# Slot-order expert outputs with gathers in attention, a rotated VectorE expert loop, and a 32 KB descriptor scratch

## The chip, the cores and the metric

One Trainium2 chip, one of its cores. The metric is device microseconds of one execution; the kernel before was run three times (534.05 to 536.91 us, median 535.9 us).

## The reference, cut to what matters

A "macaron" layer over 8 sequences of 256 tokens of width 128: half a mixture-of-experts block (here **f1**), attention, and half a mixture-of-experts block again (**f2**), each with a residual.

```python
x = x + 0.5 * ffn(layernorm(x))       # f1
x = x + attention(layernorm(x))       # 8 sequences, causal, 8 differential heads
x = x + 0.5 * ffn(layernorm(x))       # f2, same weights

def ffn(x):                           # 2048 tokens, 8 experts, top 2
    probs, idx = top_k(softmax(x @ Wr + br), 2);  probs /= probs.sum()
    h = LN(relu(x @ W1[e] + b1[e])) * g1 + be1    # 128 -> 512
    y = LN(relu(h @ W2[e] + b2[e])) * g2 + be2    # 512 -> 128
    return sum over the two chosen e of probs[e] * y[e]
```

## The kernel before, in words

Each expert block computes only the chosen (token, expert) rows. The routing phase sorts the 4096 rows by expert into 39 slot tiles of 128 rows (each expert padded to whole tiles); the tiles are worked on in 20 pairs, pair p being tiles 2p and 2p+1 (the last pair has one tile). All five engines run their own hand-written program; the order of the work is fixed by it, and engines meet at semaphores.

**The expert loop, by engine**, for pair n:
- GpSimd (`moe_gpsimd`, L302) gathers the token rows of a tile from `xn_scratch` in device memory into one of four buffers `xg` with an indirect DMA (L308), and scatters the finished rows of a tile from `yo` into `y_scratch`, in token order, with an indirect DMA (L315). Per pair it waits until TensorE has turned pair p+2 (`xTp`), issues the two gathers for pair p+4, waits for ScalarE's `yf`, and issues the two stores of pair p-1. Its program is unrolled.
- TensorE (`body` in `moe_tensor`) turns the hidden rows of pair n (L595), turns the gathered rows of pair n+2 (L578), multiplies pair n+1 by W1 (L586) and pair n by W2 (L604, 16 matmuls into bank 7).
- ScalarE copies the turned hidden rows out (L451), then the turned inputs (L422), takes the roots for the two norms (L433, L437), applies the first relu (L429) and writes `yo` (L444).
- VectorE takes the statistics of the hidden rows (`stats1`: L795 BATCH_NORM_STATS2, then L800 the aggregate that gives `mv1`), then `y_part` (L807 reciprocal, L810 bank 7 into `yy`, which frees the bank) and `y_norm`.

Pairs 2 to 15 run in a hardware loop of two pairs an iteration on TensorE, ScalarE and VectorE; pairs 0, 1 and 16 to 19 are unrolled. At the head of each iteration TensorE and VectorE read the expert numbers of the coming tiles into registers (`experts`, L48). On VectorE this read stands between the aggregates of `stats1` at the end of one iteration and `y_part` at the head of the next.

**From f1 into attention.** SyncE's queue (`moe_sync`, L284) waits for all scatters (`yst0`, `yst1`) and loads the token-order rows into `yk`, one DMA per sequence, eight in all (L296). VectorE adds the weighted rows of sequences 0 and 1 to `xs` itself (`early_combine`, L1259); GpSimd does the others during attention (`combine`). TensorE runs 47 matmuls on constants meanwhile (`keep_warm`, L1092).

**Attention** is a pipeline of 11 turns; in turn t sequence t is normalised and projected, t-1 gets its scores and row maxima, t-2 its exponentials and values, t-3 its output. VectorE's turn 0 is: statistics of sequence 0, `norm(0)` once GpSimd has given the reciprocal root (L953), `early_combine(1)`, and then `split(0, 0)` (L1291) on the projections that ScalarE has copied. GpSimd's turn t: the root for sequence t (L953), `combine(t+1)`, the root for the output norm of t-3 (L959).

After f2, SyncE loads `yk` again and VectorE and TensorE combine the rows.

Of the kernel before, what the change touches and what calls it, by code (L numbers as in the profile page):

```python
# [14 lines left out]
BF16 = mybir.dt.bfloat16  # L15
# [27 lines left out]
YBASE = TOPK * TT  # L43

# [34 lines left out]
def build(nc, x, Wq, Wk, Wv, Wo, lq1, lk1, lq2, lk2, Wr, br, W1, b1, g1, be1, W2, b2, g2, be2, out, stages=("f1", "at", "f2")):  # L79
    with ExitStack() as ctx:  # L80
# [79 lines left out]
        posi = sb("posi", [P, TOPK * TT], I32)  # L160
        hi_i = sb("hi_i", [P, TOPK * TT], I32)
# [4 lines left out]
        oh_hi = sb("oh_hi", [P, 2, 40, TOPK * TT], BF16)  # L166
# [28 lines left out]
        yk = sb("yk", [P, TT, TOPK, DIM])  # L195
# [50 lines left out]
        oTs = sb("oTs", [P, 2, 2, 2 * P])  # L246
# [6 lines left out]
        mpart = sb("mpart", [P, 2, P], BF16)  # L253
        prob = early[:].rearrange("p (g s e) -> p g s e", g=HEADS, s=2)
# [3 lines left out]
        osq = sb("osq", [P, 2, HEADS, VD])  # L258
# [18 lines left out]
        LOADED = [(0, 0), (4 * 16, 4 * 16, 0, 0)]  # L277

        def loads(b, last):

            ring = [sems[k][n] for k in (("f1", "f2") if last else ("f1",)) for n in ("yld0", "yld1")]
            return ring[b % len(ring)], LOADED[last][b % len(ring)] + 16 * (b // len(ring) + 1)

        def moe_sync(sp, S, first, last):  # L284
# [3 lines left out]

            sp.wait_ge(S["yst0"], 16 * PAIRS)
            sp.wait_ge(S["yst1"], 16 * (SLOT_TILES - PAIRS))  # L290
            rows_y = y_dram[YBASE:YBASE + TOPK * TOK, :].rearrange("(p a) d -> p a d", p=P)
            for b in range(BATCH):
                loaded, full = loads(b, last)
                if full > LOADED[last][b % len(LOADED[last])] + 16:
                    sp.wait_ge(loaded, full - 16)
                sp.dma_start(yk[:, 2 * b:2 * b + 2].rearrange("p t k d -> p (t k) d"), rows_y[:, 4 * b:4 * b + 4, :]).then_inc(loaded, 16)  # L296
            if last:
                for b in range(BATCH):
                    sp.wait_ge(S["comb"], COMBINED[b])
                    sp.dma_start(out[b].rearrange("(u p) d -> p u d", p=P), xs[:, 2 * b:2 * b + 2, :]).then_inc(s_out, 16)  # L300

        def moe_gpsimd(pool, S, first):  # L302
# [64 lines left out]
        def moe_scalar(act, S, first):  # L367
            if first:
                act.activation(spad[:], eps_c[:], ACT.Sqrt)
# [313 lines left out]
        def moe_vector(dve, S, step, first):  # L683
# [48 lines left out]
            step(dve.tensor_scalar(hi_i[:], posi[:], 7, None, ALU.arith_shift_right))  # L732
# [37 lines left out]
            step(dve.scalar_tensor_tensor(dest_f[:], slot_f[:], 0.0, spare[:], ALU.is_equal, ALU.mult))  # L770
            dve.tensor_tensor(dest_u[:], dest_f[:], slot_f[:], ALU.add).then_inc(S["dest"], 1)
# [18 lines left out]
            def stats1(m, u, k=2):  # L790
# [5 lines left out]
                last.then_inc(S["bn"], 1)  # L796
                dve.wait_ge(S["bn"], m + 1)
# [39 lines left out]
            def body(n, u, es=None, kh=2):  # L837
# [16 lines left out]
            for n in range(PAIRS - 4, PAIRS):  # L854
                body(n, n % 2, e[2 * (n - PAIRS + 4):2 * (n - PAIRS + 4) + 2], kh=left[n + 1])
# [12 lines left out]
        diag = early[:, 0:2 * TT * P].rearrange("p (t k e) -> p t k e", k=TOPK, e=P)  # L868

        def gate_diagonals(eng, tiles):  # L870

            eng.wait_ge(sems["f2"]["gsum"], 1)
            for t in tiles:
                for k in range(TOPK):
                    g = gate[:, k, t:t + 1]
                    if eng is nc.scalar:
                        last = eng.activation(diag[:, t, k, :], ident[:], ACT.Copy, scale=g)
                    else:
                        last = eng.tensor_scalar(diag[:, t, k, :], ident[:], g, None, ALU.mult)
            last.then_inc(s_diag, 1)  # L880

        def combine_tensor(pe, S):
            pe.wait_ge(s_diag, 2)
            for b in PE_BATCHES:
                pe.wait_ge(*loads(b, True))
                for t in (2 * b, 2 * b + 1):
                    for k in range(TOPK):
                        last = pe.matmul(bank[BE2_BANKS[t // 4]][:, (t % 4) * DIM:(t % 4 + 1) * DIM], diag[:, t, k, :], yk[:, t, k, :],
# [3 lines left out]
        def combine_vector(dve, S):  # L892

            def weigh_rows(b, done):
                dve.wait_ge(*loads(b, True))
# [726 lines left out]
```

## Time and profile before

| | us |
|---|---|
| runs (three) | 535.9, 534.05, 536.91; median 535.9 |
| the profiled execution, its own time | 536.99 |
| its span, first to last instruction | 535.2 |
| mean granted TensorE clock | 0.936 |
| f1, from the first gather to the last `yo` | 41.5 to 177.0 |
| attention, from the first early combine to f2's routing | 183.0 to 356 |
| f2, from its first gather to its last scatter | 385.9 to 519.7 |

The profiled execution is one run of the program; the span leaves about 1.8 us of its time outside. A line of the trace reads: start, duration (us), engine, line of the kernel, operation, what is written from what, count, and in square brackets the time for which the engine sat idle before it and what released it. "PEld" is the weight load of a matmul, "remote" a releaser that the trace could not name, "issue" a wait for nothing that it shows.

### The profile page before, as it was taken

Reading aid. Unit: us, or ns where it says so; the run is one execution under the profiler, and the core shown is the slowest. Engines: PE = TensorE matmul, PEld = TensorE weight load, DVE = VectorE, ACT = ScalarE, POOL = GpSimd, SP = SyncE. Lnnn points to the kernel's source line nnn. Section 1 sums busy time; section 2 is a strip of 40 time slices with the busy share of each in tenths; the row PEclk is TensorE's granted clock in tenths of the full one; section 3 lists DMA queues with packets and bytes.
Section 4 is the critical chain, followed back from the end, with each engine's and each line's share of the span. In section 5 each row is a group of like instructions: output and inputs, shape, how many; then the busy total and the mean of one; then the engine's idle time right before and its main releaser. Section 6 shows DMA issues by size and latency. Waiting matters only on the chain.

```text
span 535.2 us, 11947 instructions
## 1 busy us (share of the span) xinstructions
PE 454.1 (85%) x3780; PEld 306.1 (57%) x3781; DVE 356.4 (67%) x1243; ACT 291.7 (54%) x587; POOL 227.5 (43%) x282
## 2 busy tenths in 40 slices
PE   8999887888898986988988898677989797887986
PEld 7563655756675444555555554454546666665654
DVE  5676565566677557787887775666817666666774
ACT  2294855545565255877778785651045364555640
POOL 8654475566644222044144022120155665566340
PEclk9798999798899997999999997996799798899999
DMA  8901011111110320000000000001011111112117
GB/s 253 288 2 29 29 46 39 39 44 39 39 34 31 104 70 2 2 2 1 4 0 0 0 2 1 1 2 80 5 42 35 45 39 39 39 43 40 25 36 235
DMA packets 13733, 24.19 MB, mean 45 GB/s; under 512 B 3465, under 2 KB 6209, under 8 KB 13442
## 3 DMA queue, kind: packets, MB, share of 16 engines
q1 hardware_dynamic: 8306, 12.93, 7.7%
q0 software_dynamic: 5392, 10.80, 7.2%
q8 instruction: 21, 0.34, 0.3%
q14 instruction: 14, 0.11, 0.1%
HBM read 15.43 MB, written 8.26 MB: 44 GB/s over the span
## 4 chain that ended last, share of the span: by engine, by line
PE 36%; DVE 19%; ACT 15%; issue 12%; another core or an unknown queue 6%; DMA 4%; POOL 4%; DVEq 2%; ACTq 0%; SPq 0%; POOLq 0%
PE bank L604 5%; DVE mx L1317 4%; DVE st L795 4%; ACT wide L429 3%; PE bank L595 3%; ACT early L986 2%; PE bank L1452 2%; DMA yk<-y_scratch 2%; PE bank L554 2%; PE bank L1101 2%; PE bank L511 2%; PE bank L1162 2%; ACT hT L451 2%; PE bank L1144 2%
## 5 line engine op out<-in xcount | busy, mean ns | idle before, releaser
L604 PEld LDWEIGHTS bank<-w2c,hT 128*128 128x128 f32 x624 | 80.5, 206 | 58.4 <-issue 58.4
L604 PE MATMUL bank<-w2c,hT 128*128 x624 | 85.6, 295 | 32.9 <-ACT hT L451 27.0
L308 POOL DMA_INDIRECT xg<-xn_scratch,slot_u x78 | 75.7, 970 | 88.4 <-DVE slot_u L759 39.9
L315 POOL DMA_INDIRECT y_scratch<-yo,dest_u x78 | 77.1, 988 | 69.8 <-ACT yo L444 53.3
L451 ACT COPY hT<-bank 128x1024 f32<-128x1024 f32 (+1 forms) x40 | 39.6, 989 | 66.6 <-remote 39.9
L586 PE MATMUL bank<-w1s,xT 128*128 x156 | 74.0, 596 | 0.5 <-ACT xT L422 0.5
L1317 DVE TENSOR_REDUCE mx<-bank 128x4 f32<-128x1024 f32 (+1 forms) x48 | 58.4, 1221 | 18.7 <-PE bank L1132 18.6
L795 DVE BATCH_NORM_STATS2 st<-wide 128x6 f32<-128x512 f32 x78 | 50.3, 685 | 25.1 <-ACT wide L429 12.9
L986 ACT ACTIVATE early<-bank 128x768 f32<-128x768 f32 x64 | 51.8, 812 | 23.7 <-PE bank L1152 23.1
L595 PE MATMUL bank<-ident,wide 128*128 128x128 f32 x312 | 46.1, 295 | 5.3 <-issue 2.8
L595 PEld LDWEIGHTS bank<-ident,wide 128*128 128x128 f32 x312 | 38.5, 153 | 11.4 <-issue 7.8
L810 DVE SCALAR_TENSOR_TENSOR yy<-bank,r,b2p 128x128 f32<-128x128 f32 x78 | 25.2, 351 | 29.2 <-remote 19.3
L429 ACT ACTIVATE wide<-bank 128x1024 f32<-128x1024 f32 (+1 forms) x40 | 39.4, 986 | 5.8 <-PE bank L586 4.5
L953 POOL TENSOR_TENSOR ars<-ave,neg_half 128x2 f32<-128x2 f32 x8 | 5.6, 702 | 77.2 <-DVE ave L1276 77.2
L586 PEld LDWEIGHTS bank<-w1s,xT 128*128 128x128 f32 x156 | 27.2, 195 | 19.4 <-issue 19.4
L959 POOL TENSOR_TENSOR orr<-oms,neg_half 128x16 f32<-128x16 f32 x7 | 20.3, 2906 | 39.3 <-DVE oms L1352 39.3
L978 ACT COPY wide<-bank 128x1024 bf16<-128x1024 bf16 x32 | 32.2, 1012 | 6.0 <-PE bank L1101 5.8
L437 ACT ACTIVATE sd<-mv,eps_c 128x2 f32<-128x2 f32 (+1 forms) x40 | 11.8, 295 | 34.7 <-DVE mv L821 21.5
L1144 PE MATMUL bank<-mxT,sel 64*128 64x384 bf16 x128 | 22.0, 340 | 9.9 <-ACT early L986 8.3
L511 PE MATMUL bank<-iota_rep,ones 128*128 128x512 bf16 x114 | 30.0, 419 | 0.0
L444 ACT ACTIVATE yo<-yz,r 128x128 f32<-128x128 f32 x78 | 27.0, 393 | 3.9 <-DVE yz L833 3.2
L833 DVE SCALAR_TENSOR_TENSOR yz<-yy,mv,g2b 128x128 f32<-128x128 f32 x78 | 24.1, 349 | 0.0
(288 smaller groups left out, 860.8 us busy)
## 6 DMA issues: line engine op xcount, KB each, us to landing
yk<-y_scratch SPq DMA_DIRECT2D x16, 256.0 KB, 3.2
w1s<-in_L_ffn_W_dram SPq DMA_DIRECT2D x1, 2048.0 KB, 9.4
xn_scratch<-xn SPq DMA_DIRECT2D x2, 1024.0 KB, 4.9
xg<-xn_scratch,slot_u POOLq DMA_INDIRECT x78
y_scratch<-yo,dest_u POOLq DMA_INDIRECT x78
out_dram<-xs SPq DMA_DIRECT2D x8, 128.0 KB, 2.3
g2b<-in_L_ffn_g_dram POOLq DMA_DIRECT2D x1, 512.0 KB, 5.5
early<-in_L_attn_Wq_dram SPq DMA_DIRECT2D x1, 64.0 KB, 15.5
```

Of the source, the lines that this page charges most:

```text
L308: pool.indirect_dma_start(out=xg[:, u, :], out_offset=None, in_=xn_dram, in_offset=bass.IndirectOffsetOnAxis(ap=slot_u[:, n:n + 1], axis=0 ...
L315: pool.indirect_dma_start(out=y_dram, out_offset=bass.IndirectOffsetOnAxis(ap=dest_u[:, 2 * p + j:2 * p + j + 1], axis=0), in_=yo[:, p % 2 ...
L429: act.activation(hh[:, u, 0:k, :], banks[:, 1 + 2 * u:1 + 2 * u + k, :], ACT.Relu).then_inc(S["relu"], 1)
L451: act.copy(hT[:, u, 0:k, :], banks[:, 5:5 + k, :]).then_inc(S["hTc"], 1)
L511: pe.matmul(bank[bk][:], ones16[:], iota_rep[:, 0:64, :].rearrange("p a b -> p (a b)"), start=True, stop=True)
L586: last = pe.matmul(bank[1 + 2 * u + j][:], xT[:, u, j, :], w1s[:, bass.ds(e * FF, FF)], start=True, stop=True)
L595: last = pe.transpose(bank[5 + j][:, c * P:c * P + P], hh[:, u, j, c * P:(c + 1) * P], ident[:])
L604: last = pe.matmul(bank[7][:, j * DIM:(j + 1) * DIM], hT[:, u, j, c * P:(c + 1) * P], w2c[:, bass.ds(e * (FC * DIM) + c * DIM, DIM)], star ...
L795: last = dve.bn_stats(st1[:, u, j, :], hh[:, u, j, :])
L986: act.activation(prob[:, g], quad[:, low:low + 2, 0:3 * P], ACT.Exp).then_inc(A["prob"], 1)
L1144: pe.matmul(o, sel[r:r + 64, g:g + 1].to_broadcast([64, P]), mxT[r:r + 64, :], start=True, stop=False)
L1317: dve.tensor_reduce(mx[:, c:c + 2 * per].rearrange("p (a q) -> p q a", q=2), quad[:, low:low + 2, :].rearrange("p q (a e) -> p q a e", a=p ...
```

## The change

Three parts, made together.

1. The program is built with a scratch of 32 KB a partition for the descriptors of GpSimd's DMAs, where it had the builder's default (the call named no size). To make room in SBUF, `yk` (16 tiles) becomes the ring `yk4` (8 tiles, four sequences), `oh_hi`, `oTs` and `osq` share one tensor, and f2's rows go to the second half of `early`.
2. In f1 the finished tiles are stored in slot order by SyncE's queue, one plain DMA per pair, instead of GpSimd's two scatters. In attention GpSimd gathers the rows of each sequence with four indirect DMAs (two tiles, two choices) at the positions `posi`: sequence 0 as soon as all stores have landed, sequence 1 behind the first root (turn 0), and sequence t+2 at the end of turn t. `early_combine` and `combine` wait for these. f1's two operations for the scatter's positions fall away; f2 still scatters as before. The matmuls on constants ahead of attention become 59.
3. VectorE's loop is rotated: the aggregates of pair n (`moments1`) move from the end of one `body` to the head of the next, so that the read of the expert numbers stands between BATCH_NORM_STATS2 and the aggregates.

```diff
+YRING = 4
...
-        posi = sb("posi", [P, TOPK * TT], I32)
+        posi = sb("posi", [P, TOPK * TT], U32)
...
-        oh_hi = sb("oh_hi", [P, 2, 40, TOPK * TT], BF16)
+        turned_o = sb("turned_o", [P, 2 * 2 * 2 * P + 2 * DIM])
+        oh_hi = turned_o[:].bitcast(BF16).rearrange("p (s e a) -> p s e a", s=2, e=40)
...
-        yk = sb("yk", [P, TT, TOPK, DIM])
+        yk4 = sb("yk4", [P, 2 * YRING, TOPK, DIM])
...
+        ROWS = 16 * 2 * TOPK
...
+            if first:
+                for p in range(PAIRS):
+                    k = min(2, SLOT_TILES - 2 * p)
+                    sp.wait_ge(S["yf"], p + 1)
+                    sp.dma_start(y_dram[2 * p * P:(2 * p + k) * P, :].rearrange("(j p) d -> p j d", p=P), yo[:, p % 2, 0:k, :]
+                                 ).then_inc(S[f"yst{p % 2}"], 16)
+                return
...
+            if first:
+                for p in range(PAIRS - 4):
+                    pool.wait_ge(S["xTp"], p + 3)
+                    for j in tiles[p + 4]:
+                        gather(2 * p + 8 + j, 2 * (p % 2) + j)
+                return
             pool.wait_ge(S["dest"], 1)
...
-                    act.wait_ge(S[f"yst{u}"], (m - u) * 16)
+                    act.wait_ge(S[f"yst{u}"], (m - u) * (8 if first else 16))
...
-            step(dve.scalar_tensor_tensor(dest_f[:], slot_f[:], 0.0, spare[:], ALU.is_equal, ALU.mult))
-            dve.tensor_tensor(dest_u[:], dest_f[:], slot_f[:], ALU.add).then_inc(S["dest"], 1)
+            if not first:
+                step(dve.scalar_tensor_tensor(dest_f[:], slot_f[:], 0.0, spare[:], ALU.is_equal, ALU.mult))
+                dve.tensor_tensor(dest_u[:], dest_f[:], slot_f[:], ALU.add).then_inc(S["dest"], 1)
...
                     last = dve.bn_stats(st1[:, u, j, :], hh[:, u, j, :])
                 last.then_inc(S["bn"], 1)
+
+            def moments1(m, u, k=2):
                 dve.wait_ge(S["bn"], m + 1)
                 dve.memset(hold[:, 0:1], 0.0)
...
-            def body(n, u, es=None, kh=2):
+            def body(n, u, es=None, k=2, kh=2):
+                moments1(n, u, k)
                 if es is not None:
                     y_part(n - 1, 1 - u, es)
                     y_norm(n - 1, 1 - u, es)
...
+            def rows(b):
+
+                if b >= 2:
+                    pool.wait_ge(S[f"yld{b % 2}"], b // 2 * ROWS)
+                if b >= YRING:
+                    pool.wait_ge(S["comb"], b - YRING + 1)
+                for t in (2 * b, 2 * b + 1):
+                    for k in range(TOPK):
+                        c = k * TT + t
+                        pool.indirect_dma_start(out=yk4[:, t % (2 * YRING), k, :], out_offset=None, in_=y_dram[0:SLOT_TILES * P, :],
+                                                in_offset=bass.IndirectOffsetOnAxis(ap=posi[:, c:c + 1], axis=0)
+                                                ).then_inc(S[f"yld{b % 2}"], 16)
...
-            def turn(t, par):
+            pool.wait_ge(S["yst0"], 8 * PAIRS)
+            pool.wait_ge(S["yst1"], 8 * PAIRS)
+            rows(0)
+            for t in range(BATCH + 3):
                 A_, B_, C_, D_ = stages_of(t)
                 if A_:
 
                     pool.wait_ge(A["var"], t + 1)
                     pool.tensor_tensor(ars[:], ave[:], neg_half[:, 0:2], ALU.pow).then_inc(A["rs"], 1)
-                if A_ and not (isinstance(t, int) and t in (0, BATCH - 1)):
+                if t == 0:
+                    rows(1)
+                if A_ and t not in (0, BATCH - 1):
                     pool.wait_ge(A["xn"], t + 1)
-                    combine(t + 1, 1 - par)
-                if D_ and not (isinstance(t, int) and t == BATCH + 2):
+                    combine(t + 1)
+                if D_ and t != BATCH + 2:
                     pool.wait_ge(A["msq"], t - 2)
                     pool.tensor_tensor(orr[:], oms[:], neg_half[:, 0:2 * HEADS], ALU.pow).then_inc(A["rms"], 1)
+                if t + 2 < BATCH:
+                    rows(t + 2)
...
-            keep_warm(47)
+            keep_warm(59)
...
-                dve.wait_ge(*loads(b, False))
+                dve.wait_ge(sems["f1"][f"yld{b}"], ROWS)
...
-    nc = _bacc.Bacc("TRN2", target_bir_lowering=False, num_devices=1)
+    nc = _bacc.Bacc("TRN2", target_bir_lowering=False, num_devices=1, dynamic_dma_scratch_size=32768)
```

## Rows read from the trace of the kernel before

**Rows 1.** windows, f1 and f2: length; busy PE, PEld, DVE, ACT, POOL; clock, DMA, GB/s

```profile
69.74:157.82 88.08, 73.66 (x420) 56.53 (x421) 56.25 (x238) 46.77 (x98) 53.42 (x55) 0.92 0.15 40
410.25:499.30 89.05, 74.03 (x421) 56.57 (x421) 57.26 (x238) 46.77 (x98) 53.46 (x55) 0.92 0.15 40
```

**Rows 2.** timeline of TensorE, f1: W2 matmuls of pairs 7 to 10

```profile
103.25 1.95 PE L604 MATMUL bank<-w2c,hT 128*128 x16
...
108.56 2.05 PE L604 MATMUL bank<-w2c,hT 128*128 x16 [0.56 <-DVE yy L810]
...
113.47 1.95 PE L604 MATMUL bank<-w2c,hT 128*128 x16
...
121.62 1.62 PE L604 MATMUL bank<-w2c,hT 128*128 x8 [3.04 <-ACT hT L451]
```

**Rows 3.** timeline of all engines, pair 10: the hold

```profile
115.58 1.06 PE L595 MATMUL bank<-ident,wide 128*128 128x128 f32 x8 [0.17 <-ACT wide L429]
...
116.48 0.38 PE L578 MATMUL bank<-ident,xg 128*128 128x128 f32 x2
...
120.38 1.01 ACT L451 COPY hT<-bank 128x1024 f32<-128x1024 f32 x1 [4.24 <-remote]
...
120.45 0.63 DVE L810 SCALAR_TENSOR_TENSOR yy<-bank,r,b2p 128x128 f32<-128x128 f32 x2 [2.21 <-remote]
...
120.59 0.98 POOL L308 DMA_INDIRECT xg<-xn_scratch,slot_u  x1 [1.59 <-remote]
```

**Rows 4.** waits, whole span: total us, times, longest

```profile
ACT hT L451 <- remote: 39.9, 10, 4.3
```

**Rows 5.** waits in f1's loop alone (the first stretch of rows 1)

```profile
ACT hT L451 <- remote: 19.7, 5, 4.2
```

**Rows 6.** timeline of GpSimd ahead of that hold: first and last of a run of six

```profile
111.57 1.00 POOL L315 DMA_INDIRECT y_scratch<-yo,dest_u  x1 [1.41 <-ACT yo L444]
...
118.02 0.98 POOL L315 DMA_INDIRECT y_scratch<-yo,dest_u  x1 [0.30 <-issue]
```

**Rows 7.** timeline, start of f2: first and eighth of eight gathers, last turned tile

```profile
385.90 1.11 POOL L308 DMA_INDIRECT xg<-xn_scratch,slot_u  x1 [34.21 <-DVE slot_u L759]
...
392.30 0.33 PE L635 MATMUL bank<-ident,xg 128*128 128x128 f32 x1
...
394.82 0.94 POOL L308 DMA_INDIRECT xg<-xn_scratch,slot_u  x1 [0.30 <-issue]
```

**Rows 8.** timeline of VectorE at an iteration's end without a hold

```profile
104.50 1.29 DVE L795 BATCH_NORM_STATS2 st<-wide 128x6 f32<-128x512 f32 x2 [0.89 <-issue]
...
105.93 0.15 DVE L800 BATCH_NORM_AGGREGATE mv<-st 128x2 f32<-128x6 f32 x1
...
107.04 0.17 DVE L807 RECIPROCAL r<-sd 128x2 f32<-128x2 f32 x1 [0.97 <-issue]
```

**Rows 9.** timeline, from f1's last output to attention's first split

```profile
176.58 0.40 ACT L444 ACTIVATE yo<-yz,r 128x128 f32<-128x128 f32 x1 [0.52 <-DVE yz L833]
...
182.99 1.14 DVE L1259 SCALAR_TENSOR_TENSOR xs<-yk,gate,xs 128x128 f32<-128x128 f32 x4 [4.06 <-DMA yk<-y_scratch]
...
185.23 0.74 POOL L953 TENSOR_TENSOR ars<-ave,neg_half 128x2 f32<-128x2 f32 x1 [6.56 <-DVE ave L1276]
...
186.52 1.13 DVE L1259 SCALAR_TENSOR_TENSOR xs<-yk,gate,xs 128x128 f32<-128x128 f32 x4
...
189.56 0.43 DVE L1291 TENSOR_SCALAR hT<-hT 128x512 f32<-128x512 f32 x1 [1.91 <-ACT hT L1040]
```

**Rows 10.** the eight output stores of SyncE's queue: issue to landing

```profile
DMA to landing us min/median/max: 1.8/2.3/3.8
```

**Rows 11.** timeline of GpSimd: the roots of turn 1 and of a middle turn of attention

```profile
194.78 0.70 POOL L953 TENSOR_TENSOR ars<-ave,neg_half 128x2 f32<-128x2 f32 x1 [8.82 <-DVE ave L1276]
...
245.95 0.70 POOL L953 TENSOR_TENSOR ars<-ave,neg_half 128x2 f32<-128x2 f32 x1 [9.35 <-DVE ave L1276]
```

**Rows 12.** windows: TensorE's clock after the hold (columns as in rows 1)

```profile
123.00:124.00 1.00, 1.00 (x7) 1.00 (x6) 0.90 (x3) 0.95 (x3) 0.00 (x0) 0.50 0.20 66
```

More of the change, by code:

```diff
@@ L274, in build, with loads, moe_sync @@
         NMASK = 18
[L277 to L284, printed above, removed]
+        ROWS = 16 * 2 * TOPK
+        def loads(b):
+            ring = (sems["f2"]["yld0"], sems["f2"]["yld1"], sems["f1"]["dest"], s_ld_w2)
+            return ring[b % 4], 16 * (b // 4 + 1) + (16 if b % 4 == 3 else 0)
+        def moe_sync(sp, S, first):
             sp.wait_ge(S["xn"], TT)
             sp.dma_start(xn_dram.rearrange("(p t) d -> p t d", p=P), xn[:]).then_inc(S["xnst"], 16)
+            if first:
[5 more added lines that the diff above has]
+                return
             sp.wait_ge(S["yst0"], 16 * PAIRS)
@@ L292, in moe_sync @@
             for b in range(BATCH):
-                loaded, full = loads(b, last)
-                if full > LOADED[last][b % len(LOADED[last])] + 16:
+                loaded, full = loads(b)
+                if b >= 4:
                     sp.wait_ge(loaded, full - 16)
[L296 to L300, printed above, removed]
+                sp.dma_start(yk_last[:, 2 * b:2 * b + 2].rearrange("p t k d -> p (t k) d"), rows_y[:, 4 * b:4 * b + 4, :]).then_inc(loaded, 16)
+            for b in range(BATCH):
+                sp.wait_ge(S["comb"], COMBINED[b])
+                sp.dma_start(out[b].rearrange("(u p) d -> p u d", p=P), xs[:, 2 * b:2 * b + 2, :]).then_inc(s_out, 16)
         def moe_gpsimd(pool, S, first):
@@ L867, in build, with diag_at @@
         COMBINED = (4, 8, 9, 9, 13, 17, 18, 18)
-        diag = early[:, 0:2 * TT * P].rearrange("p (t k e) -> p t k e", k=TOPK, e=P)
+        def diag_at(t):
+            return t // 8 * 4 + t % 4
         def gate_diagonals(eng, tiles):
@@ L884, in combine_tensor @@
             for b in PE_BATCHES:
-                pe.wait_ge(*loads(b, True))
+                pe.wait_ge(*loads(b))
                 for t in (2 * b, 2 * b + 1):
                     for k in range(TOPK):
-                        last = pe.matmul(bank[BE2_BANKS[t // 4]][:, (t % 4) * DIM:(t % 4 + 1) * DIM], diag[:, t, k, :], yk[:, t, k, :],
+                        last = pe.matmul(bank[BE2_BANKS[t // 4]][:, (t % 4) * DIM:(t % 4 + 1) * DIM], diag8[:, diag_at(t), k, :], yk_last[:, t, k, :],
                                          start=False, stop=(k == TOPK - 1), skip_group_check=True)
@@ L965, in turn @@
                     pool.tensor_tensor(rstd[:, 0:TT - 4], sdev[:, 0:TT - 4], neg_half[:, 0:TT - 4], ALU.pow).then_inc(F["sd"], 1)
-            turns(pool, turn)
         def att_scalar(act):
-            act.activation(spad[:], eps_c[:], ACT.Exp)
+            act.activation(spad, eps_c[:], ACT.Exp)
             def turn(t, par):
```

49 lines of the change are left out of this document (25 added, 24 removed).

## The prediction

> **What bounds the kernel now.** I read the windows first, then the timeline of TensorE, then the waits. Each expert block spends most of its time in 14 like pairs: 88.08 us from pair 2's W2 matmuls to pair 16's in f1, 89.05 us in f2 [rows 1]. That is 6.29 and 6.36 us a pair, with TensorE busy for 74 of 88 us, and so no engine is full. The timeline of f1 shows why [rows 2]: from pair 8 to pair 9, inside an iteration of the loop, 4.91 us pass; from 7 to 8, across an iteration's end, 5.31 us; from 9 to 10, also across an end, 8.15 us.
>
> The long one is a hold. TensorE ends turning pair 10's hidden rows at 116.64 and its inputs at 116.86, but three engines that wait for what TensorE has done go on together only at 120.38, 120.45 and 120.59, each released by something "remote" [rows 3]. One late engine can't make this; it is as if TensorE's signals came 3 to 4 us late. There are ten such waits in the span and five of them in f1's loop [rows 4, 5], so f2 has the other five. What goes before is on GpSimd [rows 6]: six indirect DMAs without a pause longer than 0.30 us, two scatters, two gathers, two scatters, from 111.57 to 119.00. A DMA takes about 0.98 + 0.30 = 1.28 us there, so that four a pair need 5.1 us, more than the 4.91 us of an undisturbed pair: GpSimd falls behind, and the waits for it are made up in such runs. Gathers alone do not show it: in f2's start eight come one behind the other from 385.90 to 395.76, and TensorE works through its tiles beside them [rows 7].
>
> **The change, part by part.**
>
> *Stores of f1 to SyncE's queue.* 39 scatters leave GpSimd, which keeps 39 gathers: 2 x 1.28 = 2.6 us a pair under 4.91, and no run of more than two. SyncE's queue, idle there before, issues 20 stores behind `yf`; nothing in f1 is queued behind them, and `yo` is written again two pairs later, 9.8 us on, against 2.3 us for such a store to land (1.8 to 3.8) [rows 10]. What a mix of plain stores and gathers does is not in the trace. Bounds: the hold goes wholly (nearest: gathers alone, rows 7), or stays wholly. I take the first, since both the run of six and the scatters are gone. The pairs then go at the undisturbed pace: 7 x (4.91 + 5.31) = 71.5 us for 88.1, **-16.5 us**. The five holds are 3.3 us each in this sum.
>
> Of this part the Trainium skill speaks against the gain ("DMA: Bandwidth & Descriptors", "Issuing engines are not separate DMA queues"): DMAs from the SyncE, ScalarE and GpSimd queues all end on the same 16 DMA engines, and another issuer saves only the issuing time. By that rule alone the traffic of f1 is what it was, and the hold would stay if it came from the traffic. Rows 6 and 7 point to the issuing instead; the case is the second rival below.
>
> *The rotated loop.* At an iteration's end VectorE runs BATCH_NORM_STATS2 until 105.79, the aggregates until 106.08, and then sits for 0.97 us before the reciprocal, while it branches and reads the expert numbers [rows 8]. Put between statistics and aggregates, this work of the sequencer can run under the second statistics (half of 1.29 us). I take half of the 0.97 us, 0.45, as gained; bounds are 0, if the read waits for the statistics, and 0.9. The aggregates come up to 0.5 us later; ScalarE's root behind them first waits for its copies (1.01 us and more from L451), which covers it. The gain counts only where there is no hold, as otherwise VectorE waits 2.2 us for bank 7 right after [rows 3]: 8 ends in f1 (**-3.6 us**), and 3 of 8 in f2 (**-1.4 us**).
>
> *The gathers ahead of attention.* Before, 6.0 us lie between the end of f1's last `yo` (176.98) and the first early combine (182.99) [rows 9]. After: a store must land, 2.3 us [rows 10]; GpSimd, which waits for it, starts 0.3 us later; and four gathers take 6.4 us from the first one's start until the last tile can be read (385.90 to 392.30) [rows 7]. That makes 9.0: **+3.0 us** on the path. The 12 more constant matmuls lie in this wait.
>
> Behind it is a second wait, which I think costs more. Sequence 1's gathers stand behind sequence 0's root on GpSimd, which ends at 185.97, and VectorE's `early_combine(1)` stands ahead of `split(0, 0)`. Before, its rows had long been loaded: it ran at 186.52, and VectorE was even 1.91 us early for the split at 189.56 [rows 9]. After, the rows are there 0.3 + 6.4 us behind the root, at 192.67 on the old clock, and the combine takes 1.13 us: the split starts at 193.8 for 189.56, **+4.2 us**. Behind the split are ScalarE's casts, the pieces and TensorE's turns, all of the first turn, and nothing else is ready. TensorE's 18 constant matmuls of that turn end where they did, so that it rests 4.2 us more than before; after the 3.04 us ahead of L604 in the hold [rows 2] it ran at a granted clock of 0.50, its lower level of 1.2 GHz [rows 12]. With pieces of 0.4 us on the path I take **+1.0 us**; bounds 0 and 2.
>
> *Later gathers.* Per turn four, 5.1 us, at the end of GpSimd's turn. In a middle turn it idles 9.35 us before the next root [rows 11], so they are hidden, with 4 us to spare; if that cover failed, the roots and everything in VectorE's `norm` would be late by the rest. In turn 0 eight go in a row, 10.3 us from the root; the next root was wanted 8.8 us after it [rows 11], and now 4.2 us later still. Sequences 4 to 7 wait for `comb` of a sequence four earlier, done turns before.
>
> *The rest at nothing.* f1's two short operations for the positions fall away on VectorE where it next waits for ScalarE and TensorE; the new addresses and types change no instruction's shape. The scratch: GpSimd's DMAs take 0.94 to 1.00 us each, with a constant 0.30 us between, also in the middle of runs [rows 6, 7]; no wait for room is to be seen, so the larger one gains nothing. Bounds: 0, or f2's holds (third rival).
>
> **The sum** against the profiled execution: -16.5 - 3.6 - 1.4 + 3.0 + 4.2 + 1.0 = -13.3 us; 536.99 - 13.3 = 523.7. The median of the runs stands 1.1 us under that execution, so 522.6 us.
>
> **The rivals.**
> 1. *The read does not overlap* (the rotation doesn't do what it says): the 5.0 us are not gained, 527.6. For it: the trace shows no such read under running statistics. Against: TensorE reads the same numbers at the head of the iteration, and the first matmul behind them waits only 0.17 us, for ScalarE [rows 3].
> 2. *The hold stays in f1*, on the other side: the DMA engines still carry stores and gathers mixed, and if TensorE's signals are late for that, the 16.5 us stay, the rotation gains only at f1's three free ends (2.2 us less), and attention's start still costs 8.2: 522.6 + 16.5 + 2.2 = 541.3 us. For it: holds appear only where scatters and gathers are mixed. Against: no run of six is left. It decides where four of the five holds stay: 522.6 + 4 x 3.75 = 537.6, no change; with fewer it is faster.
> 3. *The scratch frees f2 too*: if the hold is a shortage of descriptor room, f2's pairs go at GpSimd's own 4 x 1.28 = 5.14 us, 72 for 89 us: 505.6 us. For it: the holds come with the fourth to sixth DMA of a run. Against: GpSimd itself never waits for room, and eight gathers in a row pass.
>
> **How the numbers follow.** Forecast 0.62; rival 1, with the gathers somewhat dearer, 0.08; rival 3, 0.16; four holds left, 0.04; rival 2, 0.10. A difference under 0.5% is about what a measurement of this kernel can't tell from none. So faster 0.86, same 0.04, slower 0.10. The range goes down to rival 3, 505, and up to rival 1 with 1.5 us more for each of the two waits for gathers, 531; it leaves out 0.14.
>
> **What would show it.** Right: in f1 no "remote" wait of L451, pairs of about 4.9 us and ends under 5.0; f2's stretch near 89 us with its holds; the first early combine 9 us behind the last `yo`, and a wait of some 6 us ahead of the second. Wrong: holds in f1; f2 well under 85 us; GpSimd's roots late behind gathers; a VectorE idle of 0.9 us now between statistics and aggregates.

## The result and the profile after

541.13 us against 534.83 us, medians of 13 runs each (538.61 to 549.02, and 533.47 to 538.53): ratio 1.0119, 95% interval 1.0088 to 1.0149. The change made the kernel **slower by 1.2%**; the forecast was 522.6, faster by 2.5%. The profiled execution took 536.04 us (span 534.2). It lies below all 13 runs. Against the profile of e3 below, the same code but for the scratch, the first pairs start early in it (the third pair's W2 at 64.7 us, 68.0 in e3; in the other runs at 65.9 to 69.5) and its third turn of attention is short (19.89 us, 23.09 in e3). So I read it stage by stage.

The windows of the expert stages, from the W2 matmuls of pair 2 to those of pair 16, as in [rows 1] (length; busy PE, PEld, DVE, ACT, POOL; clock, DMA share, GB/s):

```profile
64.73:134.18 69.45, 67.80 (x421) 50.47 (x422) 55.16 (x239) 47.12 (x99) 23.85 (x26) 1.00 0.20 51
409.35:498.95 89.60, 75.72 (x422) 59.72 (x422) 56.19 (x240) 46.61 (x98) 54.06 (x56) 0.89 0.15 41
```

f1 lost 18.63 us; TensorE is busy for 67.8 of its 69.45 us, at the full clock. f2 is as it was. The waits of the whole span, to be read beside [rows 4]:

```profile
ACT hT L467 <- remote: 23.2, 6, 4.0
...
ACT early L1026 <- remote: 13.3, 3, 4.5
DVE xs L1299 <- DMA yk<-y_scratch,posi: 12.7, 2, 6.7
DVE mx L1357 <- remote: 12.0, 4, 3.5
```

The six holds of `hT` are all in f2. New are the lines of L1026 and L1357: ScalarE's exponentials and VectorE's row maxima, in attention. The kernel before has no such line there. The timeline from f1's last output on answers to [rows 9]:

```profile
152.75 0.40 ACT L460 ACTIVATE yo<-yz,r 128x128 f32<-128x128 f32 x1 [0.52 <-DVE yz L852]
...
161.82 1.14 DVE L1299 SCALAR_TENSOR_TENSOR xs<-yk,gate,xs 128x128 f32<-128x128 f32 x4 [6.72 <-DMA yk<-y_scratch,posi]
...
164.06 0.74 POOL L990 TENSOR_TENSOR ars<-ave,neg_half 128x2 f32<-128x2 f32 x1 [3.94 <-DVE ave L1316]
...
171.44 1.14 DVE L1299 SCALAR_TENSOR_TENSOR xs<-yk,gate,xs 128x128 f32<-128x128 f32 x4 [5.95 <-DMA yk<-y_scratch,posi]
...
172.50 0.42 DVE L1331 TENSOR_SCALAR hT<-hT 128x512 f32<-128x512 f32 x1
```

From the last output's end to the first early combine 8.67 us pass (before 6.01); from the first root (164.06) to the first split 8.44 (before 4.33). Then attention loses more at every turn. Windows of attention by turn, from one root of the statistics to the next, the third to the sixth; first the kernel before, then the changed one:

```profile
209.57:227.24 17.67, 15.56 (x245) 9.73 (x244) 12.15 (x27) 14.06 (x24) 3.60 (x7) 0.96 0.01 2
227.24:245.95 18.71, 16.51 (x256) 10.50 (x255) 15.46 (x35) 14.55 (x26) 6.63 (x8) 1.00 0.01 2
245.95:265.44 19.49, 17.41 (x265) 11.38 (x264) 15.33 (x35) 15.25 (x26) 6.61 (x9) 1.00 0.01 3
265.44:283.47 18.03, 15.84 (x250) 9.85 (x248) 15.46 (x35) 14.10 (x25) 6.61 (x8) 1.00 0.00 0
```

```profile
194.21:214.10 19.89, 15.33 (x245) 9.49 (x244) 12.16 (x27) 14.07 (x24) 7.48 (x12) 0.99 0.06 15
214.10:236.71 22.61, 17.88 (x240) 10.93 (x239) 15.60 (x35) 13.77 (x24) 10.88 (x13) 0.85 0.05 13
236.71:260.98 24.27, 19.55 (x266) 12.65 (x266) 15.57 (x35) 15.28 (x26) 10.64 (x13) 0.86 0.05 13
260.98:284.26 23.28, 18.65 (x248) 11.67 (x245) 15.58 (x35) 14.42 (x25) 10.62 (x12) 0.85 0.05 12
```

VectorE and ScalarE do the same work in the same time; the turns are 2.2, 3.9, 4.8 and 5.3 us longer, and in the last three TensorE's granted clock falls from 1.00 to 0.85. Over all seven steps from the first root (164.06) to the last (304.04) it is 139.98 us against 117.01 (185.23 to 302.24): **23 us lost** behind the 18.6 that f1 gave. That the span of this execution is no longer than before (534.2 us, 535.2) is due to 5.0 us less ahead of f1's window and 2.7 less between the last root and f2's. What happens inside a turn, in the timeline of the fifth:

```profile
247.23 1.20 POOL L961 DMA_INDIRECT yk<-y_scratch,posi  x1 [0.18 <-issue]
...
248.73 0.95 POOL L961 DMA_INDIRECT yk<-y_scratch,posi  x1 [0.30 <-issue]
...
249.37 0.22 PE L1192 MATMUL bank<-wide 48*128 48x128 bf16 x2
...
249.71 0.51 PE L1172 MATMUL bank<-wide 48*128 48x128 bf16 x2
249.99 0.94 POOL L961 DMA_INDIRECT yk<-y_scratch,posi  x1 [0.30 <-issue]
...
251.24 0.94 POOL L961 DMA_INDIRECT yk<-y_scratch,posi  x1 [0.30 <-issue]
252.93 0.81 ACT L1026 ACTIVATE early<-bank 128x768 f32<-128x768 f32 x1 [4.41 <-remote]
253.06 1.23 DVE L1357 TENSOR_REDUCE mx<-bank 128x4 f32<-128x1024 f32 x1 [3.42 <-remote]
...
253.80 0.50 PE L1184 MATMUL bank<-mxT,sel 64*128 64x384 bf16 x2 [3.21 <-ACT early L1026]
```

TensorE ended the scores of both kinds at 249.6 and 250.2, but ScalarE and VectorE go on only at 252.93 and 253.06, behind the last of four gathers. It is the hold of [rows 3] in another stage; and L1184, which took 0.34 us ahead of it (at 246.55 and 248.97), takes 0.50 behind it, where the granted clock is 0.50 (253.8 to 254.8).

The semaphore records of this trace show whose signals are late. Of TensorE's 447 updates 38 come 1 to 4.5 us after the end of the instruction that makes them, none of these in f1's window; of the 1398 updates by VectorE, ScalarE and GpSimd none does before the program's last instruction.

### The profile page after: what moved, and what is told of

Same layout as the page of the kernel before. It is cut to its first block, busy times and chain, and to the rows that moved or that the text cites. A ratio compares the mean times of both kernels' runs of the same rounds, so it can differ in the third digit from the quotient of the medians.

```text
span 534.2 us, 11930 instructions
## 1 busy us (share of the span) xinstructions
PE 454.8 (85%) x3792; PEld 308.4 (58%) x3793; DVE 354.8 (66%) x1241; ACT 292.3 (55%) x587; POOL 219.8 (41%) x275
## 4 chain that ended last, share of the span: by engine, by line
PE 30%; DVE 24%; ACT 17%; issue 12%; another core or an unknown queue 7%; DMA 4%; DVEq 2%; POOL 2%; ACTq 0%; SPq 0%; POOLq 0%
ACT wide L445 5%; DVE st L812 5%; DVE mx L1357 3%; ACT wide L1018 2%; ACT early L1026 2%; PE bank L620 2%; PE bank L1141 2%; DVE yy L829 2%; DVE st L835 2%; PE bank L602 2%; PE bank L527 2%; PE bank L570 2%; DVE yy L833 2%; PE bank L1202 2%
## 5 line engine op out<-in xcount | busy, mean ns | idle before, releaser
L620 PE MATMUL bank<-w2c,hT 128*128 x624 | 84.1, 292 | 17.5 <-ACT hT L467 15.5
L1357 DVE TENSOR_REDUCE mx<-bank 128x4 f32<-128x1024 f32 (+1 forms) x48 | 58.6, 1222 | 29.8 <-PE bank L1172 17.7
L1026 ACT ACTIVATE early<-bank 128x768 f32<-128x768 f32 x64 | 51.8, 812 | 36.6 <-PE bank L1192 23.0
L325 POOL DMA_INDIRECT y_scratch<-yo,dest_u x39 | 38.5, 988 | 33.2 <-ACT yo L460 25.6
L611 PE MATMUL bank<-ident,wide 128*128 128x128 f32 x312 | 44.3, 287 | 5.1 <-ACT wide L445 3.3
L961 POOL DMA_INDIRECT yk<-y_scratch,posi x32 | 31.9, 998 | 35.3 <-DMA y_scratch<-yo 26.7
L829 DVE SCALAR_TENSOR_TENSOR yy<-bank,r,b2p 128x128 f32<-128x128 f32 x78 | 24.7, 351 | 28.7 <-remote 18.6
L611 PEld LDWEIGHTS bank<-ident,wide 128*128 128x128 f32 x312 | 36.5, 148 | 11.5 <-ACT wide L445 6.0
L1184 PE MATMUL bank<-mxT,sel 64*128 64x384 bf16 x128 | 22.5, 349 | 18.0 <-ACT early L1026 16.2
```

The lines of the kernel that those rows point to most:

```text
L325: pool.indirect_dma_start(out=y_dram, out_offset=bass.IndirectOffsetOnAxis(ap=dest_u[:, 2 * p + j:2 * p + j + 1], axis=0), in_=yo[:, p % 2 ...
L611: last = pe.transpose(bank[5 + j][:, c * P:c * P + P], hh[:, u, j, c * P:(c + 1) * P], ident[:])
L620: last = pe.matmul(bank[7][:, j * DIM:(j + 1) * DIM], hT[:, u, j, c * P:(c + 1) * P], w2c[:, bass.ds(e * (FC * DIM) + c * DIM, DIM)], star ...
L1026: act.activation(prob[:, g], quad[:, low:low + 2, 0:3 * P], ACT.Exp).then_inc(A["prob"], 1)
L1357: dve.tensor_reduce(mx[:, c:c + 2 * per].rearrange("p (a q) -> p q a", q=2), quad[:, low:low + 2, :].rearrange("p q (a e) -> p q a e", a=p ...
```

## The experiments

Theory: runs of GpSimd's gathers and scatters, one straight behind the other, hold back TensorE's signals. Ratios are to the kernel before on the same chip, five rounds each, with the 95% interval.

**Whose transfers?** Attention's rows as plain transfers, from SyncE and from GpSimd:

```diff
 # e1, SyncE
+sp.dma_start(yk4[:, 2 * (b % YRING) + j // 2, j % 2, :], y_dram[n * P:(n + 1) * P, :]).then_inc(...)
 # e5, GpSimd, at the gathers' place
-pool.indirect_dma_start(out=yk4[...], in_=y_dram[0:SLOT_TILES * P, :], in_offset=...)
+pool.dma_start(yk4[...], y_dram[n * P:(n + 1) * P, :])
```

> Left out: the sorting of attention's rows. SyncE loads the same number of 128-row tiles of the scratch (32, one transfer each) in slot order, so each batch gets rows of other tokens; GpSimd issues no transfer in attention, and everything else is as in the changed kernel. Theory (held signals): the runs of four gathers that GpSimd issues one straight after the other hold TensorE's signals back. With no such run no wait of ScalarE's exponentials or VectorE's row maxima is put down to a remote releaser (13.3 and 12.0 us in the changed kernel), the steps from the second batch's root to the last come back from 126.3 us to about 108, and the two waits of VectorE for the first rows (12.7 us together) shrink to about 5: 541 less 18 to 25, so 516 to 523 us, 0.965 to 0.978 of the kernel before. Rival (traffic): it is the 32 more transfers beside attention that slow it, whoever issues them; then the steps stay near 126 us and the time falls by no more than the 6 us at the entry, to 535 or above (1.00).

> Left out: the sorting of attention's rows. GpSimd issues the same four transfers of 128 rows a batch, at the same places and one straight after the other, but as plain transfers of a tile in slot order, without a list of row numbers. Theory A (any run of transfers from GpSimd's own queue holds TensorE's signals): the remote waits of ScalarE's exponentials and VectorE's row maxima stay above 15 us together, and the time stays at 1.00 to 1.02 of the kernel before. Theory B (only those with a list of row numbers do): the remote waits vanish and the time falls to 0.965 to 0.985. Both leave the wait at the entry about as it is.

Both leave out the sorting, so the rows are those of other tokens. e1: 518.81 us, 0.9657 [0.9622, 0.9693]. No remote wait in attention; the third to sixth steps are 17.51, 18.58, 19.24 and 18.14 us. The traffic is there, the loss is not. e5: 520.78 us, 0.9700 [0.9661, 0.9738], again without a remote wait, although its timeline has GpSimd issue four in 2.23 us, faster than any gather:

```profile
221.69 2.23 POOL L961 DMA_DIRECT2D yk<-y_scratch  x4
```

From the first root to the last, e5's 28 transfers are 897 packets and 1.84 MB, the changed kernel's 28 gathers 896 packets and 1.84 MB, on the same queue of the profile (q0): neither the traffic nor the queue makes the difference. So theory B: it takes transfers with a list of row numbers.

**How long a run, how long a pause?** The 32 gathers two and two (e2), eight in a row (e6), four with an addition on GpSimd between them (e9; expected to take 0.71 us, it took 0.62 to 0.64 in the lines below), and one at a time (e8; e7 is e2 with one VectorE step moved, below):

```diff
 # e2: two ahead of GpSimd's combine, two behind its root
+if 0 < t and t + 2 < BATCH: rows(t + 2, 0)
 # e6
-if t + 2 < BATCH: rows(t + 2)
+if t + 2 < BATCH and t % 2 == 0: rows(t + 2); rows(t + 3)
 # e9: between two gathers of a run
+pool.tensor_tensor(yo[:, 0], ident..., ident..., ALU.add).then_inc(s_pause, 1)
 # e8: one ahead of the combine, three behind the root
+rows(t + 2, (1, 2, 3), (None, None, (A["prob"], t * 8 - 10), (A["prob"], t * 8 - 8)))
```

> The 32 gathers are all there, but from the second turn on a batch's four are issued as two and two, with GpSimd's combine and its root for the outputs between them. Theory (held signals): a run of two with a pause behind it holds nothing, as the changed kernel's first expert stage shows (pairs of 4.73 to 5.13 us with two gathers each); the remote waits in attention go but for the eight gathers in a row in the first turn, and the time falls by 12 to 18 us to 523 to 529 (0.978 to 0.989 of the kernel before). Rival (count): each gather costs its share wherever it stands, and the time stays within 3 us of 541 (1.007 to 1.017). Rival (worse): the pair ahead of the combine makes combine and root late by 2.5 us in each of six turns, and with the holds still there the time goes to 545 or above.

> The 32 gathers are all there, but in the turns from the first on two batches' eight are issued in a row in every second turn, so two runs of eight (third and fifth turn) stand for the five runs of four. Theory (a hold lasts from early in the run to its end): each hold grows by the four more gathers at 1.25 us, from about 4.4 to 9 or 10 us, and two or three of them cost about what five of 4 us did: 538 to 546 us, 1.00 to 1.02 of the kernel before, with remote waits of ScalarE's exponentials of 8 to 10 us each. Rival (a hold costs the same 4.4 us whatever the run's length): fewer runs, so 541 less 10 to 13: 528 to 531, 0.985 to 0.992, longest remote wait under 5 us.

> The changed kernel with the runs of four gathers left where they are, but with an addition of 128x256 numbers on GpSimd (0.71 us, its result is never read) between each two gathers of a run. Theory (it is the gathers straight behind each other that hold TensorE's signals, and about a microsecond between them is enough): the remote waits of ScalarE's exponentials and VectorE's row maxima vanish, 13 to 17 us come back, and 3 to 5 us are lost at the entry, where the first eight gathers now take longer: 526 to 533 us, 0.982 to 0.997 of the kernel before. Rival (the hold comes from four gathers within a turn, or the pause is too short): the remote waits stay, the runs only get longer, 1.010 to 1.025.

e2: 530.55 us, 0.9852 [0.9809, 0.9896], as the theory had it; one remote wait of 1.6 us is left. e9: 535.02 us, 0.9947 [0.9918, 0.9976]: four gathers in the same place, and no remote wait in attention. For the holds it is the spacing, not the count. Not all of the time comes back: the third to sixth steps are 80.07 us together, against 90.05 in the changed kernel and 73.47 in e1; what the 6.6 us over e1 are was not tested. In its timeline the gathers start 1.9 to 2.1 us apart:

```profile
249.09 1.19 POOL L969 DMA_INDIRECT yk<-y_scratch,posi  x1 [0.18 <-issue]
250.31 0.62 POOL L956 TENSOR_TENSOR yo<-ident 128x256 f32<-128x256 f32 x1
251.09 1.29 POOL L969 DMA_INDIRECT yk<-y_scratch,posi  x1 [0.16 <-issue]
252.39 0.64 POOL L956 TENSOR_TENSOR yo<-ident 128x256 f32<-128x256 f32 x1
253.19 0.97 POOL L969 DMA_INDIRECT yk<-y_scratch,posi  x1 [0.16 <-issue]
```

e6: 545.67 us, 1.0116 [1.0055, 1.0176]: the theory's time, but not its picture. No wait is over 5.52 us where I expected 8 to 10; the timeline of one run of eight shows signals coming through inside it and being held again:

```profile
254.31 1.20 POOL L961 DMA_INDIRECT yk<-y_scratch,posi  x1 [0.17 <-issue]
...
260.74 0.81 ACT L1027 ACTIVATE early<-bank 128x768 f32<-128x768 f32 x1 [5.12 <-remote]
...
262.96 1.23 DVE L1358 TENSOR_REDUCE mx<-bank 128x4 f32<-128x1024 f32 x1 [5.52 <-remote]
...
263.55 0.94 POOL L961 DMA_INDIRECT yk<-y_scratch,posi  x1 [0.30 <-issue]
...
264.36 0.37 ACT L1097 COPY oT<-bank 128x256 f32<-128x256 f32 x1 [2.31 <-remote]
```

A hold can thus end before its run does.

**The first two turns.** e7 moves `early_combine(1)` in VectorE's order from ahead of `split(0, 0)` to behind `pieces(0)`; e8 has that as well, and e13 also gives the third batch's gathers to the second turn (one behind VectorE's norm, three each behind a row maximum) and one gather of each later batch to the next turn.

> The kernel with the gathers two and two, and with VectorE's combine of the second batch moved from ahead of the first batch's split to behind its pieces. Theory: the wait of about 6 us for the second batch's gathers no longer stands in front of the first turn's chain, which gives back the prediction's 4.2 us at the entry: 0.977 of the kernel before (0.973 to 0.981), and the step from the first root to the second falls from 13.6 to about 9.5 us. Rival (the wait only changes its place, as the second batch's statistics need the same rows): 0.985, step above 12.5 us.

> As the kernel with two and two and the late combine, but each gather stands alone: one ahead of GpSimd's combine, one behind its root for the outputs, two more each behind a further pair of ScalarE's exponentials; those of the first two turns are likewise spread over VectorE's and TensorE's steps. Theory: what is left of the runs of two (steps 0.8 to 2.9 us above those without any gather) goes too: 0.965 to 0.975 of the kernel before. Rival (a run of two already costs nothing, what is left is GpSimd being late): the same as two and two with the late combine, within 0.003. Rival (the waits make GpSimd's next root late): above it by 0.005 or more, with the root of the statistics waiting for nothing.

> The kernel with single gathers and the late combine (0.979 of the kernel before), with the third batch's gathers moved from the first turn to the second, one behind VectorE's norm and one behind each of its first three row maxima, and one gather of each later batch moved to the next turn. Theory: the nine gathers in a row from the first root to the second turn held TensorE's signals there (a wait of 2.4 us of ScalarE's copy put down to a remote releaser, and the second root came only when GpSimd had issued them all); spread out, the first two steps fall from 30.1 to 25 to 27 us: 0.967 to 0.974 of the kernel before. Rival (what is left there is the plain wait for rows, or the third batch now comes late for its statistics): 0.979 or above, the second step still above 17.5 us.

e7: 530.11 us, 0.9894 [0.9863, 0.9926]. The rival came in part: the first step falls from 13.58 us (e2) to 11.07, the second rises from 15.57 to 19.35. e8: 525.51 us, 0.9786 [0.9746, 0.9827], a little above its range; its windows show where the rest is (first, second, fourth and fifth step):

```profile
167.69:178.75 11.06, 8.48 (x60) 4.52 (x57) 5.76 (x21) 3.70 (x8) 8.66 (x10) 1.00 0.16 42
178.75:197.77 19.02, 10.87 (x108) 6.76 (x106) 12.16 (x27) 7.60 (x13) 7.93 (x11) 0.68 0.07 19
...
215.80:234.78 18.98, 16.61 (x256) 10.45 (x255) 15.43 (x35) 14.71 (x26) 10.69 (x12) 1.00 0.06 16
234.78:254.42 19.64, 17.28 (x262) 11.12 (x261) 15.44 (x35) 15.31 (x26) 10.70 (x12) 1.00 0.07 16
```

From the third step on, all are within 0.52 us of e1's, which has no gathers at all: with four gathers a step, an estimate from this is 0.1 us for a single one. The second step is 4.2 us over e1's 14.79, at a clock of 0.68, behind eight gathers in a row and a ninth straight behind the root. e13: 523.20 us, 0.9756 [0.9705, 0.9808], between theory and rival: the two steps fall from 30.08 to 27.73 us where 25 to 27 were expected. No remote wait is left in attention, but GpSimd's combines now wait for their rows (11.3 us in six waits).

**The scratch and the turned loop.** e3 is the changed kernel with the scratch at its default size, e4 without the turned loop, e12 the kernel before with the turned loop alone:

```diff
 # e3
-nc = _bacc.Bacc("TRN2", ..., dynamic_dma_scratch_size=32768)
+nc = _bacc.Bacc("TRN2", ...)
 # e4 (e12 makes the opposite edit in the kernel before)
-            def moments1(m, u, k=2):
                 dve.wait_ge(S["bn"], m + 1)
...
-                moments1(n, u, k)
```

> The changed kernel with the scratch back at its default size, half of the 32 KB; nothing else differs. Theory: the size does nothing here, since the second expert stage keeps its six holds and its 89 us with 32 KB as with the default: 541 within 3 us (1.006 to 1.018 of the kernel before), with W2 matmuls of the first expert stage every 4.7 to 5.1 us. Rival (the scratch freed the first stage): the holds come back there, up to 16.5 us, and the time goes to 550 to 558. Rival (the larger scratch is what slows attention): 541 less up to 20.

> The changed kernel with VectorE's expert loop as before: a pair's aggregates stand straight behind its statistics again. By the prediction's term (0.45 us at each of eight free iteration ends of the first stage, 3 of the second: 5.0 us) the time rises to 546 (1.021 of the kernel before), and the first stage's 69.45 us from the third W2 matmul to the last goes to about 73. Rival (the turn is worth nothing, as the step between pairs is set by another engine): 541 within 2 us, first stage within 1 us of 69.45. Rival (worth more, up to the 0.97 us of idle time at all 16 pairs of both stages): 556.

> The kernel before with VectorE's expert loop turned round and nothing else. By the prediction's terms it gives 3.6 us in the first stage and 1.4 in the second: 530, 0.991. Theory after the runs so far: where GpSimd's runs of transfers set the pace, an earlier end of a pair is given back in the next hold, as the second stage takes 88.7 us without the turn and 89.6 with it: within 0.5% of the kernel before (0.995 to 1.005), five or six holds in each stage. Rival (the turn brings the pairs to 4.9 us and the holds stay five: 7.3 us in the first stage): 0.986 or below.

e3: 544.00 us, 1.0082 [1.0048, 1.0116], f1 in 69.48 us, f2 in 89.94: the size does nothing. e4: 549.05 us, 1.0193 [1.0154, 1.0232]. Its windows of f1 and f2:

```profile
68.35:145.15 76.80, 68.92 (x420) 50.41 (x420) 56.00 (x238) 46.98 (x98) 23.58 (x25) 1.00 0.18 46
423.35:512.07 88.72, 73.99 (x420) 56.38 (x420) 56.50 (x239) 46.81 (x98) 54.04 (x55) 0.92 0.15 41
```

The turn is worth 7.35 us in f1 and nothing that shows in f2 (89.6 to 94.6 us in the profiles with the turn and f2's transfers unchanged). e12: 540.40 us, 1.0036 [1.0006, 1.0066]: alone it gains nothing, as my later theory had it, and not 5 us. Its profile shows 14 holds where [rows 4] has ten; but at 545.23 us it is the slowest execution of the twelve, so how many a usual one has is not shown:

```profile
ACT hT L451 <- remote: 55.6, 14, 4.3
```

**The holds of f2.** All on e8 or e13; the pause is the same addition, 0.62 us here (0.18 us in e11), behind each two transfers (e10, e11, e14) or each one (e16). e15 lets SyncE load f2's tiles in plain order, so that GpSimd only scatters; it leaves out the sorting, and experts get other tokens.

```diff
 # e10 and e14 (e11 adds one number; e16 puts it behind every transfer)
                     for j in tiles[p + 4]:
                         gather(2 * p + 8 + j, 2 * (p % 2) + j)
+                    breathe()
                 if p >= 1:
                     for j in tiles[p - 1]:
                         store(p - 1, j)
+                    if p + 4 < PAIRS: breathe()
```

> The kernel with single gathers and the late combine (0.979 of the kernel before), and in the second expert stage the same addition of 0.71 us on GpSimd behind each two gathers and behind each two scatters. GpSimd's issue is then 5.0 and twice about 0.8 us a pair, 6.6 us at most, against 6.3 to 6.7 us that a pair takes now with the holds. Theory: the six or seven holds there (ScalarE's copies of the turned hidden rows, 4 us each) vanish, and the stage takes 85 to 92 us by GpSimd's own issue in their place: 0.970 to 0.981. Rival (the holds there have another cause than the runs, such as the scatters alone): they stay, and the pauses come on top: the stage takes 95 us or more, 0.987 or above.

> As the last, but the addition is of one number (0.18 us). GpSimd's issue is then about 5.9 us a pair. Theory with a short pause being enough: the stage falls to about 82 to 85 us, and the time to 0.962 to 0.970 of the kernel before. Rival (a pause this short leaves the run a run): the holds stay, the stage within 3 us of 89 to 94, 0.975 to 0.985.

> As the last, with the additions of 0.71 us behind each two transfers in the second expert stage. If those pauses are worth what the two ratios said (0.971 against 0.979), 0.959 to 0.967; if they only change the form of the holds (seven waits of ScalarE's copies of up to 4.5 us stayed in the trace with them), within 0.004 of the kernel without them in this call.

> Left out: the sorting of the second expert stage's input. SyncE loads its tiles of 128 tokens in their own order, so experts get other tokens; GpSimd issues the scatters of its results alone, two a pair. Else the kernel with single gathers and the late combine. Theory (the length and rate of the runs count, not that they are scatters): two a pair hold nothing, as two gathers a pair hold nothing in the first stage; the stage from the third W2 matmul to the last falls from 89 to 94 us to 70 or 71, and the time to 0.930 to 0.945 of the kernel before. Rival (scatters hold the signals by themselves): the remote waits stay, the stage above 83 us, 0.965 or above. Rival (SyncE's loads are late instead): no remote waits, but the first layer waits for its rows.

> The kernel with single gathers and the late combine, with an addition of 0.71 us on GpSimd behind every gather and every scatter of the second expert stage. GpSimd then needs about 2 us a transfer, 8 us a pair, and sets the pace: the stage takes 105 to 114 us and the time 1.00 to 1.03 of the kernel before. Theory (rate): at one transfer in 2 us, as in the attention runs with pauses, no wait of ScalarE's copies of the turned hidden rows is put down to a remote releaser. Rival (a stage whose GpSimd never rests holds the signals at any rate): such waits stay, three or more above 3 us.

e11: 524.68 us, 0.9792 [0.9743, 0.9841], six holds, f2 in 90.42 us: a pause this short is none. e10: 522.34 us, 0.9710 [0.9660, 0.9759], but its profile keeps seven waits of L481 (24.7 us) and f2 in 88.29; against e8 (0.9786, on another chip) that proved little. e15: 503.22 us, 0.9377 [0.9336, 0.9418], its stage

```profile
396.31:465.20 68.89, 67.00 (x422) 50.65 (x422) 55.33 (x239) 47.02 (x98) 27.44 (x29) 1.00 0.16 52
```

so two scatters a pair hold as little as two gathers a pair. e16: 533.54 us, 0.9940 [0.9904, 0.9976]: no remote wait at all in f2 with GpSimd hardly resting, and the stage at its pace:

```profile
399.33:495.45 96.12, 77.55 (x421) 54.62 (x421) 65.69 (x247) 47.49 (x99) 85.90 (x108) 0.95 0.13 37
```

That is less than the 105 us expected (and the ratio less than 1.00), since a transfer with its pause takes 1.8 us and not 2. e14 beside e13 on the same chip: **515.48 us, 0.9603** [0.9561, 0.9646], against 0.9756. Of holds in f2 its waits keep one, of 1.8 us, where e13 has seven of 27.5 us together; the stage, e13 first and then e14:

```profile
395.13:487.38 92.25, 74.97 (x421) 58.29 (x421) 57.03 (x243) 46.95 (x99) 54.43 (x56) 0.91 0.15 40
```

```profile
397.24:481.50 84.26, 74.08 (x421) 52.38 (x421) 62.35 (x246) 47.58 (x99) 71.17 (x83) 0.96 0.16 42
```

The 8.0 us are close to the difference of the two times (0.0153 of 536.03 us, 8.2; by the two intervals about 5 to 12). e14 beats both kernels, with all of the work done. That e10, with the same f2, still had seven waits is not explained.

## Why the prediction was wrong

- **"Later gathers": the step that failed.** They were costed at nothing, "so they are hidden, with 4 us to spare". GpSimd did have the time: in the middle turns its next root waits 8 to 10 us for VectorE (before 9 to 13). But hidden was asked of GpSimd alone; the four gathers act on TensorE's signals. From the second root to the last, 126.3 us stand for 107.5, 18.9 us more (22.7 in e3's profile). That the median missed the forecast by nearly the same, 18.5 us, is chance, as other terms missed too. Without the gathers' lists (e1, e5), or with gathers one at a time (e8), those turns are back.
- The sentence behind it, "Gathers alone do not show it", drew on [rows 7]: eight gathers in a row at f2's start beside which TensorE worked. For that place the reading is right: ScalarE waited there for two of TensorE's signals (TensorE ended at 390.28 and 395.14), and they were not held:

```profile
390.32 0.38 ACT L422 ACTIVATE xT<-bank 128x256 f32<-128x256 f32 x1 [0.60 <-PE bank L635]
...
395.18 1.02 ACT L429 ACTIVATE wide<-bank 128x1024 f32<-128x1024 f32 x1 [2.13 <-PE bank L586]
```

What failed is carrying it over to attention, where runs of four held. The run of six with scatters and gathers mixed [rows 6] was read as a property of the mix; attention's gathers alone show that it is not, and e9 and e16 that spacing ends it. Why eight in a row hold nothing at f2's start stays open.
- **Stores of f1**: the holds went, as taken. The size was off: without the turn (e4) f1 takes 76.80 us, so the stores gave 11.3 us, not 16.5. The undisturbed end of an iteration, 5.31 us in [rows 2], was one value next to a hold and too small: in e4, without holds and without the turn, such ends take 6.1 us, and two pairs 11.0 against the 10.2 of the sum.
- **The rotated loop**: mechanism right in f1, size 7.35 us for 3.6. VectorE's idle time ahead of the reciprocal, 0.96 us at e4's ends (L824 at 111.03), is gone in the changed kernel (L826 at 102.80 and 107.80), and none stands between statistics and aggregates; an end falls from 6.1 to 5.0 us, at six of the seven ends in the window. In f2 none of the 1.4 us came. f1's two terms together were 20.1 us, and 18.6 came.
- **Ahead of attention**: +3.0 us was 2.7 (8.67 less 6.01); +4.2 was 4.1 (8.44 less 4.33). That the split stood behind this wait was right; that moving the combine would give it back, as expected for e7, was not, since the second step grows by more than the first loses (e2 and e7). The 1.0 us for the clock does not show in the first step, whose clock is 0.87: from root to root it is 4.1 us longer (13.66 less 9.55), no more than to the split.
- **The scratch** at nothing: right (e3), and rival 3 falls: f2 takes 89.60 us with it. From the Trainium skill ("DMA: Bandwidth & Descriptors", "The descriptor swizzle") came an estimate that there was room enough; its figure is for 1 MiB to 128 partitions, and these transfers are 64 KB. The estimate agrees with e3 in its effect, while the ring itself is in no run.
- **Rival 1** falls: the read overlaps. **Rival 2** gave 541.3 us, which is what was measured, but by luck: it kept the hold in f1, and f1 has none. What attention lost from the second root on (18.9 us) happened to be near what rival 2 left in f1 (18.7). By the rule of the Trainium skill that was cited there ("DMA: Bandwidth & Descriptors", "Issuing engines are not separate DMA queues") another issuer saves only the time of issuing. Among plain transfers the runs agree (e1 0.9657, e5 0.9700). f1's stores, once plain and on SyncE, no longer held anything, at 51 GB/s against the 40 of [rows 1], so its traffic was not the cause.

## What to carry to other kernels

When several engines that wait for TensorE go on together and late, look at what GpSimd issued in the microseconds before: transfers with a list of rows, close behind each other, can be a cost on the other engines' path even where GpSimd has time to spare. One place in which such a run held nothing does not clear another. Space them: behind other steps of GpSimd where there are some (e8), with a pause of a useless operation where there are none (e14, 8 us of 92; but e10 kept its holds). Before a cost is put at nothing because its engine idles, ask which signals pass while it runs; and a step that speeds one engine gains only where no such hold takes it back (e12).

## What the runs showed of the hardware

- Behind gathers and scatters from GpSimd some 1.25 to 1.5 us apart, engines waited for TensorE's signals for up to 4.6 us in runs of four (e3) and 5.5 in runs of eight (e6); the signals themselves came up to 4.0 and 6.1 us late there. At about 1.8 us and more apart, none was held in e16's f2 or in e9's attention; two and two with a pause, 1.5 us apart on average, did both (seven waits in e10, one of 1.8 us in e14). Plain transfers from GpSimd at 0.56 us each held nothing.
- It is TensorE's signals alone that came late (38 of 447 in the changed kernel, of the other engines' none), and not beside every run: eight gathers 1.25 us apart at f2's start held none.
- Why a list of rows does this to TensorE's signals stays open; no run looked behind it. It is also open what lets them through inside a run of eight, and at f2's start.
- The holds bring the lower clock with them: after a wait of 3.21 us L1184 takes 0.50 us for 0.34, and three of the four turns shown have a granted clock of 0.85 or 0.86 against 1.00.
